# Moving the second layer's row bias from VectorE to GpSimd, and two clip-table blocks from ScalarE to VectorE

### What is the reference?

```python
# layer 0: four heads of 32; scores clipped, masked by adj to -10, softmax within chunks of 128
scores = jnp.clip(einsum('bhnd,bhjcd->bhnjc', q, kc) / sqrt(Dh), -10.0, 10.0)
scores = jnp.where(mask == 0, -10.0, scores)
attn = softmax(scores, axis=-1)
ctx = einsum('bhnjc,bhjcd->bhnd', attn, vc)
out = layernorm(ctx @ Wo.T + bo + x) * gamma + beta
x = layernorm(x + out)
# layer 1: graph attention, masked by the rows of adj
Wh = h @ W
e = leaky_relu(Wh @ a[:D] + (Wh @ a[D:]).T)          # 0.2 slope
e = jnp.where(adj > 0, e, -inf)
h_prime = softmax(e, axis=-1) @ Wh
x = layernorm(x + elu(h_prime))
```

### What does the change do?

GpSimd makes all eight blocks of the row bias, tiles 4 to 7 first, each when its tile has landed, ahead of its residual transfers. ScalarE waits for them one by one before exponentials 7 to 10, TensorE and VectorE for all eight before the second layer of batch 0. VectorE makes clip blocks 6 and 7 in place of four bias blocks ahead of batch 0, and makes no bias blocks between its clips.

```diff
 # gpsimd, ahead of the batches
+            def row_bias(t):
+                pool.wait_ge(adj_loaded[t], 16)
+                pool.tensor_scalar(bias_n[:, t, :], adj_i[t], 0.0, NEG_BIG, ALU.is_le, ALU.mult
+                                   ).then_inc(bias_made, 1)
+            for t in range(NT // 2, NT):
+                row_bias(t)
+            for t in range(NT // 2):
+                row_bias(t)
             for i in range(B):
                 batch(i)
 # scalar
                 for g in range(0 if i else EARLY, NT * HEADS):
+                    if i == 0 and HEADS + E_SLOTS <= g < SLOTS:
+                        act.wait_ge(bias_made, g - HEADS - E_SLOTS + 1)
                     exponential(i, g, tail)
...
             exponential(0, 1, False)
-            for t in range(5, NT):
-                clip_block(t)
-            act.wait_ge(adj_cmp, NT + NT // 2)
+            clip_block(5)
             first_layer(0, False)
 # tensor
-                    pe.wait_ge(adj_cmp, 2 * NT)
+                    pe.wait_ge(bias_made, NT)
 # vector
-        BIAS_DVE = {8: 0, 12: 1, 16: 2, 20: 3}
-            def row_bias(t):
-                dve.tensor_scalar(bias_n[:, t, :], adj_i[t], 0.0, NEG_BIG, ALU.is_le, ALU.mult
-                                  ).then_inc(adj_cmp, 1)
+                    if i == 0 and g == 2:
+                        dve.wait_ge(late_clips, 2)
-                    if i == 0 and g in BIAS_DVE:
-                        row_bias(BIAS_DVE[g])
+            def clip_block(t):
+                q = slice(t * P, (t + 1) * P)
+                dve.wait_ge(adj_ps, t + 1)
+                dve.tensor_scalar(clip_t[:, :, q], adj_t(t).rearrange("p (c q) -> p c q", q=P), HI, LO,
+                                  ALU.mult, ALU.add).then_inc(late_clips, 1)
-            for t in range(NT // 2, NT):
-                row_bias(t)
+            for t in (NT - 2, NT - 1):
+                clip_block(t)
             dve.wait_ge(wa_ps, 2)
             dve.tensor_copy(wac[:], ps_u[:, HALF:HALF + 2]).then_inc(wa_ready, 1)
             first_layer(0, None)
-            dve.wait_ge(adj_cmp, 2 * NT)
+            dve.wait_ge(bias_made, NT)
```

More of the change, by code:

```diff
@@ L179, in build @@
         adj_cmp = sem("adj_cmp")
+        bias_made = sem("bias_made")
         adj_ps = sem("adj_ps")
         clip_made = sem("clip_made")
+        late_clips = sem("late_clips")
         wT_ps = sem("wT_ps")
```

### What does the profiler show before the change?

How to read it: one execution, slowest core, us unless ns; L and a number is a source line. 1 busy time by engine, 2 the same in 40 slices (tenths; PEclk the granted TensorE clock), 3 DMA queues, 4 the chain that set the end, 5 groups by cost and what they waited for, 6 DMA issues and landing times.

```text
span 802.8 us, 13841 instructions
## 1 busy us (share of the span) xinstructions
PE 724.9 (90%) x5077; PEld 420.9 (52%) x5085; DVE 722.0 (90%) x1499; ACT 649.0 (81%) x892; POOL 64.1 (8%) x84
## 2 busy tenths in 40 slices
PE   6699999998989998999899999899899998899795
PEld 4222684347833477336763378433683347733485
DVE  2799989999899988998989988999889999899786
ACT  5798698978889788896988969887788978889484
POOL 0101010100101001010000101010010100101000
PEclk9899999999999999999999999999999999999788
DMA  7434474336624295243752446434662428615100
GB/s 260 111 76 80 99 168 88 73 73 151 142 69 93 55 199 130 55 86 82 166 131 53 92 106 158 93 70 76 148 149 59 92 54 184 143 25 96 27 1 26
DMA packets 40978, 81.11 MB, mean 101 GB/s; under 512 B 6096, under 2 KB 23504, under 8 KB 40912
## 3 DMA queue, kind: packets, MB, share of 16 engines
q0 software_dynamic: 10368, 37.75, 23.0%
q1 hardware_dynamic: 29680, 42.29, 22.0%
q10 hardware_dynamic: 864, 0.20, 0.2%
HBM read 8.92 MB, written 4.19 MB: 16 GB/s over the span
## 4 chain that ended last, share of the span: by engine, by line
PE 37%; DVE 31%; ACT 17%; issue 8%; DMA 5%; SPq 0%; DVEq 0%; ACTq 0%; POOLq 0%
DVE p_sb L838 8%; DVE e_sb L838 6%; PE ps_u L738 5%; PE ps_rest L644 5%; ACT p_sb L474 5%; PE ps_u L629 5%; PE ps L726 5%; ACT p_sb L468 4%; DMA acc<-u_sb 4%; PE ps L589 4%; DVE u_sb L819 3%; ACT p_sb L407 2%; PE ps L602 2%; DVE u_sb L902 2%; DVE p_sb L956 2%
## 5 line engine op out<-in xcount | busy, mean ns | idle before, releaser
L407 ACT ACTIVATE p_sb<-ps 128x1024 f32<-128x1024 f32 x184 | 179.0, 1027 | 14.5 <-PE ps L589 7.8
L838 DVE SCALAR_TENSOR_TENSOR p_sb<-p_sb,clip_t 128x1024 f32<-128x1024 f32 x161 | 188.7, 1222 | 0.0
L589 PE MATMUL ps<-q_st,k_st 128*128 128x512 f32 x448 | 142.2, 429 | 12.0 <-ACT p_sb L407 7.5
L629 PE MATMUL ps_u<-p_sb,v_sb 128*32 128x512 f32 x736 | 119.8, 598 | 10.6 <-DVE acc L819 6.0
L589 PEld LDWEIGHTS ps<-q_st,k_st 128*128 128x128 f32 x448 | 73.8, 190 | 105.2 <-ACT p_sb L407 65.1
L738 PE MATMUL ps_u<-u_sb,p_sb 128*128 128x128 f32 x1024 | 124.9, 276 | 0.0
L644 PE MATMUL ps_rest<-p_sb,ones 128*32 128x512 f32 x736 | 122.6, 603 | 0.0
L738 PEld LDWEIGHTS ps_u<-u_sb,p_sb 128*128 128x128 f32 x1024 | 120.3, 192 | 1.3
L468 ACT ACTIVATE p_sb<-p_sb,sd_col 128x1024 f32<-128x1024 f32 x64 | 73.2, 1144 | 24.0 <-DVE row_max L956 24.0
L726 PE MATMUL ps<-ident,p_sb 128*128 128x128 f32 x512 | 70.0, 280 | 20.9 <-ACT p_sb L474 20.5
L416 ACT ACTIVATE u_sb<-ps_rest 128x1024 f32<-128x1024 f32 (+1 forms) x72 | 66.7, 926 | 25.6 <-PE ps_rest L644 25.6
(11 more groups left out here) (119 smaller groups left out, 908.6 us busy)
## 6 DMA issues: line engine op xcount, KB each, us to landing
acc<-u_sb POOLq DMA_DIRECT2D x40, 512.0 KB, 4.5
q_st<-u_sb SPq DMA_DIRECT2D x112, 128.0 KB, 2.3
k_st<-u_sb SPq DMA_DIRECT2D x112, 128.0 KB, 2.4
xb_sb<-rows POOLq DMA_DIRECT2D x16, 512.0 KB, 5.0
xb_sb<-x_sb POOLq DMA_DIRECT2D x16, 512.0 KB, 6.0
x_sb<-in_x SPq DMA_DIRECT2D x8, 512.0 KB, 4.2
out_dram<-u_sb SPq DMA_DIRECT2D x16, 256.0 KB, 2.3
u_sb<-in_adj SPq DMA_DIRECT2D x4, 512.0 KB, 8.6
```

What stands on the lines that cost most here:

```text
L407: act.activation(slot(g), ps[g % 2][:], ACT.Exp, scale=SCALE).then_inc(exp_ready, 1)
L589: mm = pe.matmul(ps[g % 2][:, s], k_st[:, h, j * P:(j + 1) * P], q_st[:, h, s], start=True, stop=True)
L629: mm = pe.matmul(ps_u[d, s], v_sb[:, j, d], probs(j, h, half), start=True, stop=True)
L838: dve.scalar_tensor_tensor(out=slot(g), in0=slot(g), scalar=LO, in1=clip_t[:, j, :], op0=ALU.max, op1=ALU.min).then_inc(probs_ready, 1)
```

### How fast was the old version?

| | |
|---|---|
| Time, median of 3 (range) | 805.67 us (804.76 to 808.86) |
| Profiled execution: time, span | 804.69 us, 802.8 us |
| Busy share PE / DVE / ACT / POOL | 90% / 90% / 81% / 8% |
| Chain that ended last: PE / DVE / ACT / issue / DMA | 37% / 31% / 17% / 8% / 5% |
| Adjacency transfers | 8 of 512 KB |
| Batch 0's first layer: DVE, PE, ACT busy in 43 to 65 us | 22.00, 20.91, 20.12 of 22.00 us |
| Granted TensorE clock, 31 to 37 us | 0.51 |

### Did it help?

New time over old: 1.0126, so slower.

The changed kernel took 816.3 us (median of 4, 814.84 to 817.5) against 805.21 us for the kernel before (median of 4): ratio of the two 1.0126, 95% interval 1.0093 to 1.0159. It is slower by 11.1 us by the medians and by 10 us by the ratio. The profiled execution took 817.01 us, with a span of 814.9 us.

A forecast was written before the change was run, and what follows sets the result against it. The prediction took the closed 3.17 us loop of TensorE and ScalarE to set the pace in layer 0 of batch 0; its terms summed to about -0.3 us, no change, giving 805.4 us, range 802.8 to 808.6.

The forecast's parts named there:

- the price of GpSimd's block: GpSimd's bias blocks, batch 0: 0.28 us per 128-column affine select, times eight, estimated 2.2 us a block, 18 us in all.
- the transfers still had their time: GpSimd's queue, batch 0: blocks end at about 36 us, residual transfers start some 13 us later, still with their time.
- The sum's own -0.3 us: Whole kernel: the effects in the first 80 us were summed to about -0.3 us, so no change.
- The other side: GpSimd blocks of 4 us or more, late transfers, VectorE's scaling waits: about 813 us; chance of slower 0.14.
- The loop of scores and two exponentials: TensorE and ScalarE, layer 0 of batch 0: closed loop of 3.17 us, whatever VectorE does beside it.
- 100% busy on VectorE: VectorE, 43 to 65 us: busy throughout but not setting the pace; removing four 0.69 us bias blocks gives the loop nothing.
- The clip blocks: Ahead of the loop: ScalarE loses two, about 2.1 of 3.16 us, yet its next exponential moves by less than 0.1 us.

### Why was the prediction wrong?

The forecast was no change, 805.4 us; the kernel came out at 816.3 us.

**The main cause.** GpSimd needs 4.1 us for a bias block of 128x1,024 columns, so the eight blocks hold its queue for 33 us, from 17.98 to 51.08 us, and the residual and accumulating transfers of batch 0 stand behind them. The first accumulation starts 9.0 us late (58.64 against 49.68 us), and VectorE waits 6.07 us before its fourth scaling, which writes the buffer that this transfer reads. With four of the blocks moved in between the accumulations, and the same work on GpSimd, the kernel took 805.46 us; with nothing computed on GpSimd and only its transfers held back to 52.02 us, the kernel before took 820.01 us (806.04 us without the delay). The late transfers alone are enough for the loss, and without them there is none.

The loss lies between the first scores of the loop and the end of layer 0 of batch 0. VectorE's addition of the accumulated sum and its joining of the norm's statistics close the layer, in the kernel before and in the changed one:

```profile
79.09 1.23 DVE L849 TENSOR_TENSOR u_sb<-u_sb,acc 128x1024 f32<-128x1024 f32 x1
...
85.29 0.17 DVE L885 TENSOR_TENSOR halves<-stats 128x8 f32<-128x8 f32 x1
```

```profile
90.44 1.23 DVE L854 TENSOR_TENSOR u_sb<-u_sb,acc 128x1024 f32<-128x1024 f32 x1 [2.88 <-DMA acc<-u_sb]
...
98.27 0.17 DVE L890 TENSOR_TENSOR halves<-stats 128x8 f32<-128x8 f32 x1
```

From the first scores to the statistics it took 60.66 us before (24.63 to 85.29) and 70.66 us after (27.61 to 98.27). With four blocks between the accumulations it took 60.59 us, and with the transfers alone held back 74.06 us.

**The step that failed: the price of GpSimd's block.** The prediction took an affine select of 128 columns, 0.28 us, times eight, 2.2 us a block, and 18 us in all. Measured were 4.0 to 4.1 us and 33 us: the term was little more than half its true size. Scaling by columns was not the fault, as blocks of 512 columns took 2.2 us; the row was one of another operation on other types, and no run tells which of the two makes the difference. With blocks cut to 512 columns the kernel took 805.64 us, no change, as the sum had it at its own price. The transfers' slack was between those: 13 us late did no harm, 28 us late did. The prediction said that the transfers still had their time, and gave no slack; the trace before shows GpSimd idle for 16.80 us ahead of its first accumulation. The sum's own -0.3 us is not worked out from the terms it names.

**The other side was named rightly.** The prediction's way to a slower kernel was a block of 4 us or more, late accumulations, and a wait of VectorE's scaling, with 813 us and a chance of 0.14 for slower. It happened so, 3 us dearer. Two things on its way had no term. The first accumulation was issued right behind the two late residual transfers and landed after 10.2 us where 4.5 us is the median:

```profile
DMA to landing us min/median/max: 2.2/4.5/10.2
```

And after the wait for the last accumulation TensorE ran slower, as windows of the kernel before and then of the changed kernel show:

```profile
core 0: us, PE busy (x) PEld busy (x) DVE busy (x) ACT busy (x) POOL busy (x), PEclk, DMA share, GB/s
80.00:86.00 6.00, 5.69 (x41) 3.69 (x34) 5.37 (x20) 2.08 (x4) 0.00 (x0) 1.00 0.00 0
```

```profile
89.00:93.00 4.00, 1.13 (x12) 0.42 (x4) 2.45 (x4) 0.67 (x2) 0.00 (x0) 1.00 0.02 3
93.00:99.00 6.00, 5.79 (x25) 4.86 (x26) 3.84 (x18) 0.60 (x1) 0.00 (x0) 0.72 0.00 0
```

TensorE was busy for 1.13 of 4 us while it waited; then the granted clock (PEclk) was 0.72 on average, which is a mixture of the 1.2 and 2.4 GHz levels. From VectorE's addition of the accumulated sum to the statistics of the norm it took 7.83 us, before 6.20 us: 1.6 us more. The waits of 6.07 and 2.88 us and these 1.6 us add up to 10.6 us, against 10.0 us lost in this stretch; small gains elsewhere are the difference.

The clock fell after the first wait as well: it was 0.52 in 70 to 73 us, and the sixteen matrix products there took 3.21 us against 1.92 us before. That cost nothing to be seen, as the fifth scaling came 5.68 us after the fourth, before 5.74 us. Nor is the fall at the end of the layer part of every late execution. With the clip blocks back on ScalarE VectorE waited 6.81 us before the fourth scaling and 0.85 us for the last accumulation, and the clock stayed at 1.00 there, with the same median of 816.25 us. How much of the 1.6 us an average execution loses is open.

**What held.** The loop of scores and two exponentials kept its 3.17 us when the bias blocks left VectorE, so 100% busy on VectorE was indeed no limit there. The clip blocks made no difference to be seen: with them back on ScalarE the kernel took 816.25 us, against 816.3 us.

**What looked like a second cause.** The profiled execution's first loop scores started 2.98 us late. They follow the landing of the last weight matrix, which took 8.1 us here and 5.7 us in the kernel before. Over six kernels the landing took 5.7, 5.8, 6.0, 6.7, 7.5 and 8.1 us, and the scores started at 24.63, 25.21, 25.28, 26.12, 27.87 and 27.61 us. In the changed kernel it ended at 11.3 us, ahead of all that the change moved: GpSimd's first block starts at 17.98 us and VectorE's first clip block at 25.62 us. With GpSimd's blocks halved the start was at 27.87 us, and the kernel's median was still that of the kernel before. So it most likely belongs to the execution and not to the change; one trace of each kernel does not prove it.

### What carries over to other kernels?

Work moved to an engine with little busy time stands, as here, in front of the transfers that this engine issues next: list them, the time each is first waited for, and compare that slack with the whole block of work. Price an operation on GpSimd from a row of the same operation and types, or treat the price as open and give its bad case the weight it deserves. If the slack is short, put part of the work between the transfers: here four blocks ahead of them and four in between cost nothing.

### What did the runs show of the hardware?

GpSimd's compare-and-multiply from int32 to bf16 took 4.03 to 4.09 us for 1,024 columns in the changed kernel and 2.18 to 2.26 us for 512 (means of four), against 0.69 us on VectorE for 1,024: about six times. The Trainium skill, "GPSIMD Engine Reference", section "Performance versus the Vector engine", gives a best case near 1.8 cycles per element and 769 ns for 512 elements, which would make about 1.5 us a block, an estimate from that page; its section "Engine selection" calls operations with one input roughly line-rate. Here the measurement differs and decides.

Some instructions of either engine took longer beside the other, at no cost to this kernel. In the changed kernel VectorE's clips of batch 0 averaged 1.32 and 1.43 us up to 50 us, against 1.22 us before, but that is the doing of three of fourteen, of 2.06, 2.05 and 1.65 us; the others kept 1.21 to 1.23 us, inside GpSimd's blocks too. Two of the four compares of the adjacency that ran beside a block took 0.86 and 0.95 us against 0.69 us; beside blocks of half the size all four kept 0.69 to 0.70 us. Single blocks of 1,024 columns took 3.63 to 4.66 us in the changed kernel, and 4.49 to 4.55 us where they stood between the accumulations; no run takes that apart. In the kernel before, VectorE's own four bias blocks ahead of batch 0 averaged 0.88 us where GpSimd issued transfers in the same stretch, and 0.69 us when those were held back. The Trainium skill, "GPSIMD Engine Reference", section "Key points", says that the two share SBUF interfaces, with contention for VectorE instructions that have two SBUF inputs or run in a 2-port mode. The trace agrees in part: the clips have two SBUF inputs, and eleven of fourteen were not lengthened.
